# Mixer and feed-forward in one block: the start of the feed-forward part moved into the last mixer step

## The edit

Both parts now issue into one block of instructions, and nothing joins all engines between them. The first layer norm, the transposes and splits of the first 512 tokens, all values of the gate and up weights and the scales are cut into points (`head`), and each engine issues these inside the mixer's last two steps. The values are made for two groups at once. The four first transposes go to four PSUM banks. The gate and up weights and their scales are loaded at the start of the mixer's steps, the first tokens' x1 as soon as the input projections are done. Several SBUF tensors of the two parts share space so that both fit. The order of instructions inside the feed-forward body is otherwise the same.

```diff
@@ mixer, sync: step(s, par, proj, norm)
             if proj:
                 seg_rhs(s + 1, 1 - par)
-            else:
-                load_ffn_x()
+            if proj and not norm:
+                sp.wait_ge(s_free, 1 + NB * NPROJ)
+                head(1)
+            if not proj:
+                sp.wait_ge(s_x1[0], 1 + s)
+                sp.wait_ge(s_x1[1], 1 + s)
+                head(2)
             sp.wait_ge(s_x1[0], 1 + s + 1)
             sp.wait_ge(s_x1[1], 1 + s + 1)
             sp.dma_start(d["x1"][bass.ds(s * T, T), :]...).then_inc(s_x1out, 16)
-            if proj and not norm:
-                load_early()
+        head(0)
         steps(sp, step)
@@ mixer, tensor: step
+            if not proj:
+                head()
             square_sums(s, proj)
@@ mixer, vector: step
                 if c > 1:
                     decayed(s, c)
+                if not proj and c == NC - 1:
+                    head(2)
                 add_skip(s, par, c)
+                if not proj and c == 1:
+                    head(1)
...
             if proj:
                 convs(s + 1, IN_TAIL[0:1])
+            else:
+                head(3)
             dve.wait_ge(s_ssq, 1 + s + 1)
...
+            else:
+                head(4)
             dve.wait_ge(s_rb, 1 + s + 1)
...
+            else:
+                head(5)
             dve.wait_ge(s_xres, 1 + s * 16 + 16)
             x1_tile(s, 0)
...
+            if proj and not norm:
+                head(0)
+            if not proj:
+                head(6)
             x1_tile(s, 1)
@@ ffn, sync
+        def head(point):
+            if point == 0:
+                sp.dma_start(scales[:], d["gu_scale"]).then_inc(s_sc, 16)
+                for half in range(2):
+                    sp.dma_start(word[HALF * half:HALF * half + HALF, :], d["gu_packed"]).then_inc(s_gw, 16)
+                sp.dma_start(shift[:], d["shift"]).then_inc(s_gw, 16)
+            if point == 1:
+                load_x(0)
+            if point == 2:
+                load_x(1)
+                for half in range(2):
+                    sp.dma_start(dword[HALF * half:HALF * half + HALF, :], d["dn_packed"]).then_inc(s_dnw, 16)
+                sp.dma_start(dscale.rearrange("p g o -> p (g o)"), d["dn_scale"]).then_inc(s_dns, 16)
+
+        def body():
+            sp.wait_ge(*ends["x1_ready"])
+            sp.wait_ge(*ends["x1_stored"])
+            for b in range(2, NBF):
+                load_x(b)
...
@@ ffn, tensor
         def transposes(i, t):
             pe.wait_ge(s_xn, i * NTF + t + 1)
-            reached(pe, s_tl, i * NTF + t)
+            if i > 0:
+                pe.wait_ge(s_tl, i * NTF + t)
+            bank = pT if i > 0 else pT0[t]
...
+        def head():
+            for t in range(NTF):
+                transposes(0, t)
+
+        def body():
+            pe.wait_ge(*ends["x1_ready"])
+            pe.wait_ge(s_wv, 1)
+            for i in range(NBF):
+                pe.wait_ge(s_tl, (i + 1) * NTF)
+                for g in range(GT):
-                if i == 0:
-                    pe.wait_ge(s_wv, g + 1)
                     for gu in range(2):
                         for k in range(KD):
                             fill(i, g, gu, k)
...
@@ ffn, vector
-        def gate_up_values(g):
-            values(words[:, :, g * GC // 4:(g + 1) * GC // 4],
-                   bits[:, 0:GC].rearrange("p (k c) -> p k c", k=KD),
-                   shift[:, :, None].to_broadcast([P, KD, GC // 4])).then_inc(s_wv, 1)
+        def gate_up_values(q):
+            c = len(gate_up_pairs(q)) * GC // 4
+            link(values(words[:, :, q * GC // 2:q * GC // 2 + c], bits[:, 0:KD * c].rearrange("p (k c) -> p k c", k=KD),
+                        shift[:, :, None].to_broadcast([P, KD, c])))
+            if q == (GT - 1) // 2:
+                dve.sem_inc(s_wv, 1)
...
         def unpacking(g, slot):
-            if slot == 1 and g + 2 < GT:
-                gate_up_values(g + 2)
             if slot == 2 and g in (1, 3, 5):
                 down_values(g // 2)
...
+        def head(point):
+            if point == 0:
+                for t in range(NTF):
+                    ln_stats(0, t)
+                ln_mean_var(0)
+                ln_var(0)
+            if point == 1:
+                scale_maximum()
+            if point == 2:
+                for n in range(1, NNEWTON):
+                    newton(s_ln, ln, 0, n)
+            if point == 3:
+                for t in range(NTF):
+                    normalise(0, t)
+                dve.wait_ge(s_gw, 48)
+                gate_up_values(0)
+            if point == 4:
+                xt_lo(0, 0)
+                xt_lo(0, 1)
+            if point == 5:
+                xt_lo(0, 2)
+                xt_lo(0, 3)
+                gate_up_values(1)
+                group_scales()
+                gate_up_values(2)
+            if point == 6:
+                gate_up_values(3)
+                gate_up_values(4)
+                gate_up_values(5)
+
+        def body():
+            dve.wait_ge(*ends["x1_ready"])
+            dve.wait_ge(s_gsc, 2)
+            dve.wait_ge(s_eps, 1)
+            for G in range(NG):
...
@@ build
+            ("w_in_h", [P, KD, PROJ], FP16), ("w_in_l", [P, KD, PROJ], FP16), ("reused", [P, 5120], FP32),
...
+        block = kept.enter_context(nc.Block())
+
+        @block.vector
+        def _(dve):
+            head, body = ffn_parts[4](dve)
+            mixer_parts[4](dve, head)
+            body()
```

More of the change, by code:

```diff
@@ L93, in units_before, with mixer @@
     return UNITS.index(k // 2) + 1
-def mixer(nc, ctx, d, early):
+def mixer(nc, ctx, kept, d, early):
     def sb(name, shape, dt=FP32):
@@ L107, in mixer @@
     w = {
-        "in_h": early["w_in_h"], "in_l": sb("w_in_l", [P, KD, PROJ], FP16),
+        "in_h": early["w_in_h"], "in_l": early["w_in_l"],
         "out_h": sb("w_out_h", [P, JT, D_MODEL], FP16), "out_l": sb("w_out_l", [P, JT, D_MODEL], FP16),
@@ L125, in mixer @@
     bI = sb("bI", [P, 2, NC, D_STATE])
-    xin = sb("xin", [P, NT, D_MODEL])
+    reused = early["reused"]
+    xin = reused[:, 4096:5120].rearrange("p (t d) -> p t d", t=NT)
     raw = sb("raw", [P, RING, TH + 1])
@@ L262, in steps, with sync @@
         step(NB - 1, 1, False, False)
-    @block.sync
-    def _(sp):
+    def sync(sp, head):
         def load_x(b):
@@ L305, in _ @@
         sp.wait_ge(s_lo, NU)
[L307 to L317, removed]
         def step(s, par, proj, norm):
@@ L526, in _, with scalar @@
         steps(pe, step)
-    @block.scalar
-    def _(act):
+    def scalar(act, head):
         def xt_hi(b, t, first=False):
@@ L709, in _, with gpsimd @@
         steps(act, step)
-    @block.gpsimd
-    def _(pool):
+    def gpsimd(pool, head):
         def skip(s, par, c):
@@ L795, in _, with vector @@
         steps(pool, step)
-    @block.vector
-    def _(dve):
+    def vector(dve, head):
         links = [0, 0]
@@ L980, in step @@
                 x_dt(s + 1, 1 - par, 1, 0)
-                head(s + 1, 1 - par)
+                second(s + 1, 1 - par)
+            else:
+                head(5)
             dve.wait_ge(s_xres, 1 + s * 16 + 16)
@@ L991, in step, with second @@
                 xt_lo(s + 2, 1)
+            if proj and not norm:
+                head(0)
+            if not proj:
+                head(6)
             x1_tile(s, 1)
-        def head(s, par):
+        def second(s, par):
             add_skip(s, par, 0)
@@ L1091, in _ @@
         decayed(0, 0)
-        head(0, 0)
+        second(0, 0)
         x_dt(0, 0, 1, 1)
@@ L1105, with gate_up_pairs, ffn @@
 NNEWTON = 15
+def gate_up_pairs(q):
+    return range(2 * q, min(2 * q + 2, GT))
 def down_groups(q):
     return range(4 * q, min(4 * q + 4, GT))
-def ffn(nc, ctx, d, early):
+def ffn(nc, ctx, kept, d, early, ends):
     def sb(name, shape, dt=FP32):
@@ L1161, in ffn @@
     hf = sb("f_h", [P, 2, TF])
+    o = [sb(f"f_o{b}", [P, NTF, D_MODEL]) for b in range(2)]
+    x = x + [sb(f"f_x{b}", [P, NTF, D_MODEL])[:] for b in range(2, NBF)]
     h_h = [sb(f"h_h{b}", [P, GT, TF], FP16) for b in range(2)]
@@ L1166, in ffn @@
     last = sb("f_last_rms", [P, 2, NTF])
-    o = [sb(f"f_o{b}", [P, NTF, D_MODEL]) for b in range(2)]
-    pQ = [bank(f"f_pQ{b}") for b in range(QB)]
     pD = [bank(f"f_pD{b}") for b in range(2)]
+    pQ = [bank(f"f_pQ{b}") for b in range(2)]
     pT = bank("f_pT")
+    pQ = pQ + [bank(f"f_pQ{b}") for b in range(2, QB)]
+    pT0 = [pT, pQ[0], pQ[1], pQ[3]]
     pEnd = [pD[0], pD[1], pQ[2], pQ[3]]
     NG = NBF * GT
+    s_sc = sem("gate_up_scales_loaded")
+    s_gw = sem("gate_up_words_loaded")
     s_dnw = sem("down_words_loaded")
+    s_dns = sem("down_scales_loaded")
     s_x = [sem(f"f_x{b}_loaded") for b in range(NBF)]
@@ L1205, in ffn @@
     s_out = [sem("f_out0_stored"), sem("f_out1_stored")]
[L1207 to L1214, removed]
```

(238 more changed lines are left out.)

82 lines of the change are left out of this document (41 added, 41 removed).

## The program it belongs to

```python
def mixer(u):                                   # u: [1, 2048, 512]
    z, xBC, dt = split(u @ W_in.T)              # 1024, 1152, 16 columns
    xBC = silu(conv4(xBC))                      # depthwise, 4 taps
    y = chunked_ssd(x, softplus(dt + dt_bias), -exp(A_log), B, C)    # chunks of 64 tokens
    y = (y + x * D) * silu(z)
    y = y * rsqrt(mean(y * y) + 1e-5) * norm_w
    return y @ W_out.T

def ffn(x):                                     # 512 -> 2 * 1408 -> 512
    w_gu = FP4_LUT[nibbles(gate_up_packed)] * gate_up_scales    # one scale per output and 128 inputs
    w_down = FP4_LUT[nibbles(down_packed)] * down_scales
    gate, up = split(x @ w_gu.T)
    y = (silu(gate) * up) @ w_down.T
    return y / sqrt(mean(y * y) + 1e-6)

x = x + mixer(layernorm(x))
x = x + ffn(layernorm(x))
```

## Where the time went without the edit

| | before |
|---|---|
| median of 3 runs | 953.98 us (950.94 to 957.47) |
| the profiled execution's own time, its span | 955.06 us, 953.3 us |
| TensorE matmul busy | 755.3 us (79%) |
| VectorE busy | 691.4 us (73%) |
| ScalarE busy | 489.9 us (51%) |
| GpSimd busy | 399.2 us (42%) |
| mean granted TensorE clock | 0.908 |

### Profiler output for the unedited kernel

One profiled execution on the slowest core, in us unless ns is written; L12 is line 12 of the kernel. 1 busy time (PEld: TensorE's weight loads), 2 busy tenths in 40 slices (PEclk: granted clock), 3 DMA queues, 4 the chain that ended last, 5 costly groups with the idle time before them and its releaser, 6 DMA issues. The chain is left out here.

```text
span 953.3 us, 14838 instructions
## 1 busy us (share of the span) xinstructions
PE 755.3 (79%) x4976; PEld 438.1 (46%) x4976; DVE 691.4 (73%) x1277; ACT 489.9 (51%) x911; POOL 399.2 (42%) x359
## 2 busy tenths in 40 slices
PE   0457789788889797897897874275669999999998
PEld 0345565565566465555655632121223444444443
DVE  5687686875876875877859763579988767886671
ACT  3663645654546435545456441044466666666651
POOL 6003252451442441443524252025576656556650
PEclk9978889989889889799899896668799999999999
DMA  9020000301101102103002041500000000010012
GB/s 332 29 46 23 14 12 15 77 2 56 38 2 67 24 2 71 23 1 91 1 24 46 1 133 61 201 0 1 0 1 1 1 0 1 1 44 1 1 45 88
DMA packets 16429, 37.59 MB, mean 39 GB/s; under 512 B 3616, under 2 KB 3808, under 8 KB 15328
## 3 DMA queue, kind: packets, MB, share of 16 engines
q1 hardware_dynamic: 16352, 36.59, 12.9%
HBM read 27.41 MB, written 9.18 MB: 38 GB/s over the span
## 5 line engine op out<-in xcount | busy, mean ns | idle before, releaser
L342 PE MATMUL pA<-m_xt_h,early_w_in_h 128*128 128x259 f16 x576 | 172.2, 299 | 51.2 <-DVE w_in_l L1019 23.2
L343 PE MATMUL pA<-m_xt_l,early_w_in_h 128*128 128x259 f16 x576 | 170.4, 296 | 0.0
L1241 PE MATMUL f_pQ<-xt_h,early_word 128*128 128x512 f16 x352 | 141.0, 400 | 37.0 <-DVE f_parts_b L1411 24.2
L344 PE MATMUL pA<-m_xt_h,w_in_l 128*128 128x259 f16 x576 | 170.1, 295 | 0.0
L1352 POOL TENSOR_TENSOR f_parts_a<-f_parts_a,f_parts_b 128x512 f32<-128x512 f32 x88 | 114.7, 1303 | 130.3 <-DVE f_parts_b L1411 130.3
L1242 PE MATMUL f_pQ<-xt_l,early_word 128*128 128x512 f16 x352 | 140.9, 400 | 0.0
L855 DVE SCALAR_TENSOR_TENSOR acc<-raw,conv_w,acc 128x256 f32<-128x256 f32 x216 | 114.8, 570 | 15.3 <-ACT raw L554 12.2
L342 PEld LDWEIGHTS pA<-m_xt_h,early_w_in_h 128*128 128x128 f16 x576 | 60.3, 105 | 90.8 <-issue 45.3
L1411 DVE SCALAR_TENSOR_TENSOR f_parts_a<-f_pQ,gsc,f_parts_a 128x512 f32<-128x512 f32 x88 | 65.8, 748 | 47.0 <-ACT f_parts_a L1284 39.7
L1284 ACT ACTIVATE f_parts_a<-f_pQ,gsc 128x512 f32<-128x512 f32 x88 | 60.4, 686 | 61.7 <-PE f_pQ L1242 61.1
L741 POOL TENSOR_TENSOR late<-late 128x256 f32<-128x256 f32 (+2 forms) x96 | 59.6, 621 | 54.1 <-ACT late L600 48.2
(11 more groups left out here) (202 smaller groups left out, 1635.9 us busy)
## 6 DMA issues: line engine op xcount, KB each, us to landing
late<-in_w_in SPq DMA_DIRECT2D x4, 1152.0 KB, 13.8
xin<-in_u SPq DMA_DIRECT2D x8, 512.0 KB, 4.6
seg_r<-seg_scratch SPq DMA_DIRECT2D x16, 256.0 KB, 5.0
late<-in_u SPq DMA_DIRECT2D x8, 512.0 KB, 4.0
x_scratch<-late SPq DMA_DIRECT2D x8, 512.0 KB, 2.8
out<-f_o SPq DMA_DIRECT2D x3, 1024.0 KB, 4.4
decay<-in_w_out SPq DMA_DIRECT2D x1, 2048.0 KB, 7.9
early_w_in_h<-x_scratch SPq DMA_DIRECT2D x2, 1024.0 KB, 11.8
```

The lines of the kernel that those rows point to most:

```text
L342: nc.tensor.matmul(out, a_h, b_h, start=start, stop=False)
L343: nc.tensor.matmul(out, a_h, b_l, start=False, stop=False)
L344: return nc.tensor.matmul(out, a_l, b_h, start=False, stop=stop)
L1241: nc.tensor.matmul(pQ[f % QB][:, :], w, xt_h[i % 2][:, k, :], start=True, stop=False)
```

## Timing with the edit

Faster: a run takes 3.0% less time than it did.

| | before | after |
|---|---|---|
| median | 954.43 us (950.94 to 957.47, 4 runs) | 926.03 us (923.96 to 927.85, 4 runs) |
| ratio | | 0.970, 95% interval 0.967 to 0.973 |
| profiled execution, its span | 955.06 us, 953.3 us | 927.85 us, 926.1 us |
| VectorE busy | 691.4 us | 695.7 us |
| mean granted TensorE clock | 0.908 | 0.915 |

The change takes 28.4 us, or 3.0%. The work is the same: VectorE is even 4 us busier, in a span that is 27 us shorter.

A forecast was written before the change was run, and what follows sets the result against it. The prediction took a serial chain, not throughput, to bound the feed-forward start, and VectorE to bound the first feed-forward block. It summed 954 - 22 - 8 + 3 = 927 us, with 918 to 937 us as the range.

The forecast's parts named there:

- -22 us (start): Between last mixer result and first feed-forward matmul: 22.6 us of serial chain, of which roughly 22 us go.
- -8 us (first block): First feed-forward block, set by VectorE: nine of ten weight-value groups leave, 10.2 us, of which 8 are counted.
- +3 us (slips in the mixer): Mixer's last step: moved work about fills VectorE's idle times; 3 us charged for places where it may not fit.
- some waits on ScalarE and GpSimd would stay: First feed-forward block: the reason for counting only 8 of the 10.2 us of weight values.
- the layer norm's 14 small Newton operations stand in a wait of similar length: Mixer's last step, ahead of an addition: the chain about fills VectorE's wait; within the 3 us charged.
- the transposes are tight: Mixer's last step, TensorE ahead of the square sums: the moved transposes barely fit; within the 3 us charged.
- GpSimd's sums may slow beside VectorE: Mixer's last step: these sums are on the path and may take longer; within the 3 us charged.
- The early weight load: Weight load moved to the start: charged nothing; only in the slower case does it delay the start by its landing time.
- The way to a slower kernel: Moved VectorE work serial in mixer's tail, no gains, early load delays start: about 960 us; slower by over 1%: 0.02.

## Afterwards

### Why the prediction was right, and what it mis-sized

The main cause, shown by the runs: the feed-forward start, some 23 us in which nothing but a serial chain ran between the last mixer result and the first feed-forward matmul, now lies in the idle times of the mixer's last step, and the first block, which VectorE sets, lost 10.2 us of VectorE work. The forecast of 927 us met 926.03 us; its terms of -22 us (start), -8 us (first block) and +3 us (slips in the mixer) came out as -22.6, -11.4 and +4.9 us, with 1.8 us more from a place that it did not name. That it came within 1 us is partly luck: the block gave 3.4 us more than forecast, and the mixer cost 3.7 us more.

**The seam: right in size.** From the start of the last mixer result to the first feed-forward matmul (the seam) it took 23.39 us before and 0.81 us after. Not all of that is overlap. With both parts in one block of instructions and the whole start still behind the mixer, the kernel took 944.11 us, and the seam was 9.3 us shorter: 3.4 us for the meeting of the engines, 6.0 us for transposes into four banks instead of one. The other 13.3 us came from placing the start in the mixer. With it placed there and the weight values of groups 2 to 10 left in the first block, the kernel took 933.02 us, with the last mixer result 2.6 us later behind a fixed event: 10.7 us net in the traces, 11.1 us in the medians.

**The first block: right mechanism, mis-sized term.** The forecast took 8 of the 10.2 us of values, since some waits on ScalarE and GpSimd would stay. None of those hid any of the work. With these values put back into the block, and nothing else moved but group 1's, the kernel took 933.02 us: counted from the first matmul, VectorE's product of each group fell another 1.10 to 1.20 us behind the changed kernel, nine times over, 10.20 us in all, and from then on the two traces run parallel to within 0.04 us, to the end. Where VectorE is busy for 19.45 of 20 us, its work counted in full. The 10.2 us are not all net: the same values in the mixer's tail made its last result 2.3 us later, so taking them out of the block is worth 7.9 us in the traces and 7.0 us in the medians. The other 1.1 us of the 11.4 are there at the first group's product, in a block that begins at the full clock: the first matmuls followed each other by 0.22 us instead of 0.43 us. That the kernel with the values put back also began at full clock and kept only this 1.1 us rules out that the clock explains the block.

**The slips in the mixer: right in kind, too small.** The forecast said that the layer norm's 14 small Newton operations stand in a wait of similar length, that the transposes are tight and that GpSimd's sums may slow beside VectorE, and charged 3 us. Measured are 4.9 us: 3.0 us up to the variance of the mixer's norm, 1.9 us behind it. (Both are counted from a mark, a residual tile of the step before, which TensorE's output projection ends and which the moved work hardly touches.)

The first part begins at the Newton chain. It took 2.8 us by itself before, and the wait ahead of the last chunk's addition was 2.74 us in the kernel before:

```profile
570.96 0.69 DVE L927 TENSOR_TENSOR late<-pY,late 128x512 f32<-128x512 f32 x1 [2.74 <-POOL late L716]
```

In the mixer's tail the chain took 5.0 us, and the addition behind it had to wait. Timeline of GpSimd and VectorE in the changed kernel:

```profile
569.47 2.23 POOL L711 TENSOR_TENSOR late<-late 128x512 f32<-128x512 f32 x1
570.49 1.23 DVE L1468 TENSOR_SCALAR early_ln<-early_ln 128x4 int32<-128x4 int32 x1
571.76 0.17 DVE L1471 TENSOR_SCALAR early_ln<-early_ln 128x4 int32<-128x4 int32 x1
571.78 1.05 POOL L703 TENSOR_TENSOR late<-late,d_skip 128x512 f32<-128x512 f32 x1
571.97 0.88 DVE L1473 TENSOR_TENSOR early_ln<-early_ln 128x4 f32<-128x4 f32 x1
...
575.50 0.69 DVE L915 TENSOR_TENSOR late<-pY,late 128x512 f32<-128x512 f32 x1
```

An operation on four columns takes 0.17 us alone; two that start while a GpSimd operation runs take 1.23 and 0.88 us, and end within 0.03 us of that operation (1.23 us from 570.49 is 571.72, the GpSimd product ends at 571.70). The Trainium skill, "SBUF — State Buffer", section "Who interferes with whom", says that where a VectorE and a GpSimd instruction both need the port pair that they share, the one that issues first has it for its whole instruction and the other is blocked; these rows agree. The addition came 2.7 us later, and with it GpSimd's product and sums, which the variance waits for; the sums started 2.0 us later behind the mark, and they were also longer, 4.30 against 3.38 us, beside VectorE's normalising.

Moving the Newton chain behind the addition brought the addition back, and the variance not at all (928.25 us): then the transposes held the square sums. Only when these transposes and the first values were put behind the square sums as well did the variance come back, to 20.34 us behind the mark against 20.08 before and 23.09 with the change, in one run of 928.04 us. So another order avoids nearly all of the 3 us. That does not make contention with GpSimd a small part of them: a chain of 2.8 us from the same start would, as an estimate, have held the addition up by only 0.4 us, and not by 2.6 us. No run kept this order without the contention, so how the 3 us divide between the two stays open.

The second part is that the moved work is more than the idle time behind the variance. In the changed kernel VectorE is busy 21.75 of the 23.6 us from there to the end of the last result:

```profile
583.00:606.60 23.60, 21.75 (x49) 0.74 0.00 0
```

(windows of VectorE alone: busy us, then clock.) One operation of the weight values, 0.68 us by itself, took 2.66 us beside a GpSimd subtraction of 2.12 us, and the values of the last five groups stand ahead of the last mixer result, which TensorE had finished at 604.15 us and VectorE took up at 605.85 us:

```profile
596.11 2.12 POOL L747 TENSOR_TENSOR late<-late 128x1024 f16<-128x1024 f32 x1 [7.77 <-issue]
596.12 2.66 DVE L1425 TENSOR_TENSOR early_word<-early_word,early_shift 128x512 int32<-128x512 int32 x1
```

Without the values of groups 2 to 10 in the tail, the last result came 2.3 us earlier: 1.1 us of it up to the variance, which group 1's values no longer precede there either, and 1.2 us behind it.

**A term that was not named.** The changed kernel reached the mark, the event from which the tail is counted, 1.84 us late. The early weight load, for which the forecast charged nothing, is not seen to delay the start: at 138.3 us the changed kernel is 1.3 us ahead. It loses 2.5 us up to 144.7 us, in which TensorE's matmuls follow each other at half clock. Windows of TensorE, its weight loads, VectorE, ScalarE and GpSimd, then the clock, before and after:

```profile
135.00:155.00 20.00, 17.24 (x136) 11.65 (x137) 16.07 (x36) 7.65 (x12) 7.46 (x5) 0.91 0.01 1
```

```profile
135.00:155.00 20.00, 18.34 (x127) 12.51 (x128) 13.63 (x32) 6.98 (x12) 7.51 (x5) 0.76 0.01 1
```

The clock falls to half in the kernel before as well, at the same place of the program: behind two pauses of TensorE around a small sum. Timelines before and after:

```profile
134.99 0.60 PE L429 MATMUL pM<-ones,late 128*128 128x1 f32 x4 [1.46 <-POOL late L741]
136.82 0.40 PE L342 MATMUL pA<-m_xt_h,early_w_in_h 128*128 128x259 f16 x1 [1.23 <-DVE var L958]
```

```profile
133.72 0.60 PE L414 MATMUL pM<-ones,late 128*128 128x1 f32 x4 [1.60 <-POOL late L728]
135.56 0.40 PE L327 MATMUL pA<-m_xt_h,early_w_in_h 128*128 128x259 f16 x1 [1.24 <-DVE var L952]
```

What differs is how long it stays: matmuls are back at the full clock by 140 us before, and only from 144.7 us on after, though TensorE is busy without a pause from 135.56 us. From 139 to 145 us the clock is 0.96 before, and 0.50 to 0.54 in all five traces of kernels with both parts in one block. Why it is given back later there was not tried and stays open, and for the kernel before there is only one trace. The other 0.6 us up to the mark are not explained either.

**The way to a slower kernel**, in which all moved VectorE work (about 22 us by the forecast) lands serially in the mixer's tail, was not taken: the tail grew by 4.9 us. From the variance to the start of the last result VectorE was busy 7.24 of 20.63 us before and 21.00 of 22.52 us after, so most of the moved work went into its idle times.

### What to carry to other kernels

Before moving work into another stage's idle times, list for each engine what stands behind it in the queue: a moved operation costs nothing only if it ends before the oldest wait there does, on every engine of its chain, and VectorE's operations beside a busy GpSimd have to be counted longer than alone. Work taken out of a stretch that its engine sets counted in full here, even though that engine also showed waits; what the same work costs in its new place has to be set against that. And two separate causes may lie in one seam: dropping the join and the single bank gave 9.3 us here without any overlap.

### What the runs showed of the hardware that was not expected

- VectorE operations of four columns, 0.16 to 0.17 us alone, took up to 1.23 us beside a GpSimd operation on 512 columns, so that a chain of 14 tiny operations grew from 2.8 to 5.0 us.
- A gain of 1.1 us ahead of the first fill was lost again because it only made TensorE's pause longer: behind 4.56 us of idle time the first feed-forward matmuls ran at half clock, behind 2.51 us and 0.84 us at the full one. The Trainium skill, "TensorE: Matmul & The Clock Gate", section "What's actually happening", says that the default state of that clock is the slow one and that activity lifts it; the first matmul took 0.61 us behind 4.56 us and 0.39 us behind the two shorter pauses, which agrees. The last pause alone does not decide it, though: in the kernel before they ran at half clock (0.61 us for the first) behind a pause of 1.41 us, with little but short transposes and waits ahead of it.
- The granted clock fell to one half behind two pauses of about 1.5 and 1.2 us with 0.6 us of work between them, in each of six traces. In five of them it was still at half after 9.0 us in which TensorE was busy without a pause; against the sixth this cost 2.5 us.
